# A third tanh tile and a new order of steps in a two-layer image-and-text encoder

### Which function is being tuned?

```python
h = tok(x)                                        # 441 image tokens of 128
h = concatenate([h, txt], axis=1)                 # 518 tokens
h = h + entmax_attention(layernorm(h))            # 8 heads
h = h + dense_experts(layernorm(h))               # 8 experts, all of them, weighted
# additive attention:
xl = layernorm(h); k = xl @ Wx; q = xl @ Wt
t = tanh(q[:, :, None, :] + k[:, None, :, :] + bt)
e = exp(einsum('bijq,qo->bij', t, Wa) + ba[0])
h = h + einsum('bij,bjd->bid', e / (e.sum(-1) + EPS), xl)
h = h + routed_expert(layernorm(h))               # each token by one expert; rows sorted by expert
```

### What does the change do?

The ring of tanh tiles has three tiles. The scratch for dynamic transfers, given where the program is made, is 8192. `PRIORITY` has other numbers, and `work` allows `tanh` of step n once `quad` of step n - 3 is done; both give another order of steps in every call of `batch`. Twenty-three loads of weights and eight stores of ones leave the setup block and are issued on SyncE in the first call with a front part, behind the load of the next image. In the passes at the end VectorE keeps the register with an expert's number for the next pass.

```diff
-TH_RING = 2
+TH_RING = 3
-PRIORITY = {("front", "act"): 225, ("back", "pe"): 125, "st": 250, "weigh": -275, "tanh": 75, "same shape": -50, "k": -275,
-            "y": -275, "quad": -200, ("route", "pe"): -200, "form": -100, ("front", "dve"): -275, "stats": -150,
-            ("back", "act"): -175, "square": -300, "turn": 225, "eval": 300, "gate": 275}
+PRIORITY = {("front", "act"): 125, "st": 300, "weigh": -300, "tanh": -75, "same shape": -175, "quad": -100, "form": 300,
+            ("front", "dve"): -200, "eval": 100, "up": 75, ("mid", "pe"): -200, ("values", "pe"): -250, ("front", "pe"): -125}
...
+        later_loads = [
+            (wout[:], w_out.rearrange("(c p) d -> p c d", p=128)),
+            (wxx[:, 0:U], Wx), (wxx[:, U:2 * U], Wx), (wt[:], Wt),
...
+            (w1[:], W1.rearrange("e d f -> d e f")),
...
+        later_loads += [(w2[:, e], W2[e].rearrange("(c p) d -> p c d", p=128)) for e in range(E)]
+        later_loads += [(x_bins[e * BIN:e * BIN + ROWS, :], ones[:]) for e in range(E)]
...
-                    (wqkv[:], w_qkv), (wout[:], w_out.rearrange("(c p) d -> p c d", p=128)),
-                    (wxx[:, 0:U], Wx), (wxx[:, U:2 * U], Wx), (wt[:], Wt),
...
+                    (wa2[0:U, :], Wa), (wa2[U:2 * U, :], Wa), (wqkv[:], w_qkv),
                 ]
-                loads += [(w2[:, e], W2[e].rearrange("(c p) d -> p c d", p=128)) for e in range(E)]
...
-                sp.wait_ge(ones_made, 1)
-                for e in range(E):
-                    sp.dma_start(x_bins[e * BIN:e * BIN + ROWS, :], ones[:]).then_inc(loaded, 16)
...
                         sp.dma_start(xb[:], x[bass.ds(x_next, 1)].rearrange("o c i j -> (o c) (i j)")).then_inc(x_in, 16)
+                        if not mid:
+                            for dst, src in later_loads:
+                                sp.dma_start(dst, src, allow_slow_non_contiguous=True).then_inc(later_loaded, 16)
...
                         sp.wait_ge(tau_written, 64)
+                        if not mid:
+                            sp.wait_ge(later_loaded, 16 * len(later_loads))
...
+                expert = [None, None]
...
-                        e = dve.value_load(e_tab[0:1, i:i + 1], min_val=0, max_val=E - 1)
+                        e = expert[i % 2] = dve.value_load(e_tab[0:1, i:i + 1], min_val=0, max_val=E - 1)
...
-                        e = dve.value_load(e_tab[0:1, j:j + 1], min_val=0, max_val=E - 1)
+                        e = expert[j % 2]
...
-    nc = bacc.Bacc("TRN2", target_bir_lowering=False, num_devices=1)
+    nc = bacc.Bacc("TRN2", target_bir_lowering=False, num_devices=1, dynamic_dma_scratch_size=8192)
```

More of the change, by code:

```diff
@@ L559, in fusion_kernel @@
         y_full, y_read, y_added = sem("y_full"), sem("y_read"), sem("y_added")
-        loaded, setup_done, zeroed, ones_made, x0_in = sem("loaded"), sem("setup_done"), sem("zeroed"), sem("ones_made"), sem("x0_in")
+        loaded, setup_done, zeroed, later_loaded, x0_in = sem("loaded"), sem("setup_done"), sem("zeroed"), sem("later_loaded"), sem("x0_in")
         vcT_full, tables_ready, box0_step = sem("vcT_full"), sem("tables_ready"), sem("box0_step")
@@ L588, in box_sum @@
                 g.tensor_tensor(sums, sums, r[i - K + 1], ALU.add).then_inc(step, 1)
+        later_loads = [
+            (wout[:], w_out.rearrange("(c p) d -> p c d", p=128)),
+            (wxx[:, 0:U], Wx), (wxx[:, U:2 * U], Wx), (wt[:], Wt),
+            (bt2[0:U, :], bt.rearrange("(u o) -> u o", o=1)), (bt2[U:2 * U, :], bt.rearrange("(u o) -> u o", o=1)),
+            (ba_s[:], ba.rearrange("(o p) -> o p", o=1).broadcast_to([128, 1])),
+            (wr[0][:], Wr), (br_s[32:32 + E, :], br.rearrange("(e o) -> e o", o=1)),
+            (wr[1][:], Wg), (br_s[64:64 + E, :], bg.rearrange("(e o) -> e o", o=1)),
+            (w1[:], W1.rearrange("e d f -> d e f")),
+            (b1_s[:].rearrange("p e c -> p (e c)"), b1.rearrange("e (c p) -> p (e c)", p=128)),
+            (b2_s[:], b2), (c1T[:].rearrange("p e c -> p (e c)"), c1.rearrange("e (c p) -> p (e c)", p=128)),
+        ]
+        later_loads += [(w2[:, e], W2[e].rearrange("(c p) d -> p c d", p=128)) for e in range(E)]
+        later_loads += [(x_bins[e * BIN:e * BIN + ROWS, :], ones[:]) for e in range(E)]
         N_LOADS, SETUP = [0], [0]
@@ L617, in _ @@
                     sp.dma_start(w1b[32 * dj:32 * dj + K, :], tW1[D + dj:D + K * K:K, :]).then_inc(loaded, 16)
-                sp.wait_ge(ones_made, 1)
-                for e in range(E):
-                    sp.dma_start(x_bins[e * BIN:e * BIN + ROWS, :], ones[:]).then_inc(loaded, 16)
-                N_LOADS[0] = 16 * (len(loads) + K + E)
+                N_LOADS[0] = 16 * (len(loads) + K)
                 sp.wait_ge(loaded, N_LOADS[0])
@@ L640, in _ @@
                 done(g.memset(valid[:], 1.0))
-                g.memset(ones[:], 1.0).then_inc(ones_made, 1)
-                pool.wait_ge(ones_made, 1)
+                done(g.memset(ones[:], 1.0))
                 done(g.iota(fill[:], [[BIN, E]], base=ROWS, channel_multiplier=0, allow_small_or_imprecise_dtypes=True))
```

### What did one profiled run look like?

The page is one execution under the profiler, slowest core; times in us unless marked ns, Lnnn a source line. Parts: engine busy times, 40 slices in busy tenths (PEclk is TensorE's granted clock), DMA queues, the critical chain, the costliest instruction groups (busy, mean ns, idle before and its releaser), DMA issues. The chain is left out here.

```text
span 5490.3 us, 110414 instructions
## 1 busy us (share of the span) xinstructions
PE 4832.1 (88%) x41783; PEld 3020.6 (55%) x41783; DVE 3394.1 (62%) x9764; ACT 3803.9 (69%) x6225; POOL 1373.7 (25%) x986
## 2 busy tenths in 40 slices
PE   4678998989898999989898989989898989996657
PEld 2346564655556564646555565646565565654256
DVE  3666576766666675766666676757666666642044
ACT  1322877969596868878686959688696969686912
POOL 2130505041321405050413214050504223030000
PEclk8589999999999999999999999999999999997789
DMA  3000101010000001010100000010100000002011
GB/s 93 23 7 20 42 3 32 17 34 17 30 20 27 23 5 45 3 32 17 34 17 31 20 16 35 4 47 1 34 17 31 20 27 23 12 8 68 1 34 44
DMA packets 74409, 139.20 MB, mean 25 GB/s; under 512 B 16290, under 2 KB 55662, under 8 KB 67566
## 3 DMA queue, kind: packets, MB, share of 16 engines
q1 hardware_dynamic: 70766, 127.30, 7.2%
q0 software_dynamic: 3072, 4.27, 0.3%
HBM read 83.40 MB, written 14.04 MB: 18 GB/s over the span
## 5 line engine op out<-in xcount | busy, mean ns | idle before, releaser
L1300 ACT ACTIVATE arena<-K,Q 128x518 f32<-128x518 f32 x4160 | 2671.0, 718 | 345.0 <-PEq L1735 217.1
L1177 PE MATMUL ps<-arena,wasel 128*32 128x259 f32 x16640 | 1160.9, 400 | 92.4 <-ACT arena L1300 85.1
L1476 DVE BATCH_NORM_STATS2 tally<-arena 104x6 f32<-104x259 f32 x2560 | 904.9, 416 | 292.6 <-ACT arena L1250 290.0
L1250 ACT ACTIVATE arena<-ps,ntau 104x518 f32<-104x518 f32 x1280 | 821.5, 689 | 373.1 <-PE ps L939 327.2
L939 PE MATMUL ps<-arena 64*104 64x259 f32 x5120 | 771.1, 420 | 106.9 <-ACT arena L1250 101.8
L1177 PEld LDWEIGHTS ps<-arena,wasel 128*32 128x32 f32 x16640 | 461.7, 112 | 696.4 <-issue 252.7
L822 POOL TENSOR_TENSOR rstd<-vare,neg_half 104x5 f32<-104x5 f32 x64 | 76.3, 1192 | 2592.3 <-DVE vare L1393 2591.9
L837 POOL TENSOR_SCALAR arena<-arena 104x518 f32<-104x518 f32 x320 | 510.1, 1594 | 614.3 <-DVE arena L1585 612.8
L1585 DVE TENSOR_TENSOR arena<-ps,tau_all 104x518 f32<-104x518 f32 x640 | 416.2, 693 | 397.1 <-PE ps L1079 391.5
L939 PEld LDWEIGHTS ps<-arena 64*104 64x104 f32 x5120 | 431.7, 176 | 411.9 <-issue 246.7
L1153 PE MATMUL ps<-w,arena 128*104 128x128 f32 x5120 | 589.7, 275 | 1.3
(11 more groups left out here) (273 smaller groups left out, 4609.6 us busy)
## 6 DMA issues: line engine op xcount, KB each, us to landing
xb<-in_x SPq DMA_DIRECT2D x17, 2048.0 KB, 8.2
arena<-arena SPq DMA_DIRECT2D x32, 1040.0 KB, 5.9
tau_all<-tau_rows SPq DMA_DIRECT2D x64, 420.9 KB
xb<-x_bins SPq DMA_DIRECT2D x72, 64.0 KB, 1.8
w<-in_L_ffn_W SPq DMA_DIRECT2D x2, 2048.0 KB, 8.5
w<-in_L_ffn_W SPq DMA_DIRECT2D x16, 256.0 KB, 6.9
out<-arena SPq DMA_DIRECT2D x8, 512.0 KB, 3.3
out<-h SPq DMA_DIRECT2D x16, 208.0 KB
```

What stands on the lines that cost most here:

```text
L1177: last = mm(ps[LOGITS][32 * g:32 * g + 32, c, 0:HALF], wasel[:, m, :], th[:, n % TH_RING, N * g + HALF * c:N * g + HALF * c + HALF], start ...
L1250: A(halves(R[:, n % RING_R, :]), P(key)[0:TW, :, 0:HALF], ACT.Relu, bias=ntau[:, hd, t:t + 1]).then_inc(READ(key), 1)
L1300: made = A(th[:, n % TH_RING, N * g:N * g + N], K2[:, 0:N], ACT.Tanh, bias=Q2[:, i:i + 1])
L1476: last = V.bn_stats(tally[:, hh, t, c, :], R[:, slot, HALF * c:HALF * c + HALF])
```

### What were the times without the change?

| what | before |
|---|---|
| median of 3 runs | 5495.57 us (5492.47 to 5503.35) |
| profiled execution: its own time, and its span | 5492.1 us, 5490.3 us |
| TensorE (PE) busy in the span | 4832.1 us (88%) |
| ScalarE (ACT) busy | 3803.9 us (69%) |
| VectorE (DVE) busy | 3394.1 us (62%) |
| GpSimd (POOL) busy | 1373.7 us (25%) |
| PE busy in the 3800 us from 1000 to 4800 us | 3541.8 us |
| ACT busy in the same stretch | 2905.4 us |
| DVE busy in the same stretch | 2559.6 us |
| mean granted TensorE clock of the same stretch | 0.97 |
| tanh (line 1300): 4160 activations | 2671.0 us, 718 ns each |

### Faster or slower?

Faster: a run takes 2.2% less time than it did.

The changed kernel takes 5376.48 us, the median of 4 runs (5372.81 to 5379.05), beside 5497.14 us for the kernel before in the same comparison. The ratio is 0.9779 with a 95% interval of 0.9762 to 0.9796.

A forecast was written before the change was run, and what follows sets the result against it. The prediction took TensorE to bound the loop, busy 3541.8 of 3800 us. Gains in setup, passes and loop, 17 + 8 + 24, made about 49 us, so 5447 us, with a range of 5405 to 5480 us.

The forecast's parts named there:

- the register load in the passes: Passes at the end: dropping the second load of the expert's number, 4.3% of a 290 us chain, was counted at 8 us.
- The setup block: Start of the kernel: with later loads gone, GpSimd's box sums end the block, so the first call starts about 17 us earlier.
- The discount for waits for TensorE: Passes at the end: some of the load's 12 us would turn into waits for TensorE, so 8 us were counted.
- the sum of three stretches: Whole kernel: the time is setup block, loop and passes at the end, with the change acting on each; about 49 us gained.
- The loop: 14 calls bound by TensorE: filling waits that the order makes gains 2 us a call, some 25 to 28 us; uncertain.
- The third tile by itself gives almost nothing: Loop: TensorE waits for a tanh tile only 2.6 us in 1020 us, so about 10 us over the loop at best.
- The halved scratch: Transfers by index: halving the scratch should cost little, as only five such transfers run in each call.

### Why was the prediction wrong?

The forecast was 5447 us, 49 us less; the measured time is 5376.5 us, 121 us less. Two steps of the prediction failed most: the register load in the passes, counted at 8 us, gave 45 us, and the calls ahead of the loop and behind it, for which the sum has no term, gave 39 us and 13 us. So two main causes carry most of the gain. One register load fewer in each of the 72 passes at the end gives 45 us of the 114 us between the two traces, and the new numbers in the priorities give 39 us in the two calls that fill the pipeline. The shorter setup gives 17.5 us, the draining call 12.9 us and the last call 4.2 us; the loop takes 5.0 us back. Putting the second load back alone in the changed kernel took 5428.9 us, with the passes back at 217.7 from 171.4 us. Giving the new numbers to the two filling calls alone, on the kernel before, took 5457.0 us, 0.9950 of the kernel before: 25 us less by the medians, with those calls 36 us shorter in the traces.

- The setup block, priced at 17 us because GpSimd's box sums, which end at 22.0 us, would end the block in place of the last stores at 39.1 us: right. The first scores start 17.5 us earlier, and the moved loads cost the first call nothing that can be seen: 194.2 us with them, 195.7 us with the new numbers but without them.
- The passes, priced at 8 us: the term that was mis-sized, by more than five times. The prediction took the 4.3% that the removed load had in the last chain, as if its neighbour would go on costing its 10.5%. A load of a register runs beside the VectorE instruction ahead of it. With one load, the next instruction starts 0.83 us after the start of the one ahead; with two, 1.45 us after. The instruction ahead lasts 0.69 us, so one load costs 0.14 us beyond its end and the second 0.62 us. Both loads together had 14.8% of 290 us, 43 us, near the 45 us that went away; the one that is left has 1.6% of 286 us, under 5 us. The discount for waits for TensorE was wrong as well: TensorE, busy 158 us of the passes in both kernels, had stood idle 58 us there and now stands idle 11 us. That it is the place, and not the count, was shown by moving the load that is left to the head of the pass, behind a 0.35 us instruction: two loads a pass as in the changed kernel, but 196.7 us for the passes in place of 171.4 us, and 5404.9 us in all.
- The calls ahead of the loop and behind it, not priced at all: "the sum of three stretches" was the step that failed. The numbers in the priorities reorder every call, and the first two, where TensorE is busy 134 of 203 us and 233 of 301 us, had more to win than the loop, where it is busy 3969 of 4253 us. With all else changed but the old numbers kept, these two calls took 201.7 and 303.2 us; with the new ones 194.2 and 270.8 us. The draining call gave 12.9 us more, with both the tile and the numbers at work: 247.2 and 254.4 us in two executions with neither, 255.4 us with the new numbers and two tiles, 241.7 with the old numbers and three, 234.3 with both changed.
- The loop, priced at a gain of 24 us (2 us for each of 14 calls, which would be 28): nothing came of it, 5.0 us more over 14 calls. The wait behind the last normalization did shrink, from 7.1 to 3.1 us for each call, but TensorE's idle time went from 20.3 to 21.9 us for each call (4253.4 less 3968.7 us, and 4258.4 less 3952.2 us, over 14), and the new order has waits of 0.8 to 1.6 us at places where the old one had none.
- "The third tile by itself gives almost nothing": a size read from a row that cannot tell it. TensorE waits for a tanh tile only 2.6 us in 1020 us, but the ring also decides which orders the scheduler may make. With the old numbers the third tile costs 3.3 us for each call of the loop; with the new numbers, going back to two tiles costs 6.2 us for each call, 87 us over the loop and 21 us in the draining call, and the kernel took 5490.17 us, 1.0003 of the kernel before. With two tiles and the new numbers the back part of a call ends last, and TensorE stands idle for its last 7.3 us; with three the back part is done some 10 us before the end, and TensorE stands idle for 2.0 us. The pair of three tiles and new numbers gives 304.2 us, the old pair 303.8 us, so in the loop the third tile does no more than make up for what the new numbers cost there.
- The halved scratch, priced at little: five transfers by index still follow one another at 1.3 us in the changed kernel, 0.30 us behind each other, as before. It was not tried by itself, but the passes are as short with the full scratch (170.5 us), and with the new numbers so is the second call (271.8 us).

What stays open: which of the numbers orders the second call better, and whether its two gains, fewer waits (12.9 us) and the higher clock (17.4 us), depend on one another, as no run changed one without the other. The same order of that call took 293.3 us in one run and 303.2 us in another, at clocks of 0.88 and 0.85. The 4.2 us of the last call have no cause shown: the same code took 228.1 us in another execution. Why three tiles with the old numbers lose 3.3 us a call was not followed further.

### What carries over to other kernels?

A share of a chain prices what stands on it now, not what is left once a neighbour is gone: for work that runs beside an engine, such as register loads, compare its time to the instruction that it hides behind. Here two loads outlasted a 0.69 us instruction by 0.76 us and one by 0.14 us. When a change alters a list of priorities, price every call that the list orders, the ones that run once too, and those with the most idle time first. A buffer that nobody waits for can still be what a new order stands on, so judge the two together.

### What did the runs show of the hardware?

A register load on VectorE's queue is not one instruction but three. The instructions of line 1956 before (ns min/median/max, first and last start us) add up to some 0.52 us:

```profile
L1956 DVEq TENSOR_LOAD <-e_tab x72: 296/304/604, 5282.1 to 5484.1; - x72
L1956 DVEq FUSED_REGOPS  x72: 183/190/190, 5282.4 to 5484.4; - x72
L1956 DVEq SEQ_ASSERT  x72: 23/23/23, 5282.6 to 5484.6; - x72
```

From start to start of VectorE's instructions a second load added 0.62 us. The rows of one pass of the kernel before show the loads one behind the other beside the instruction: it starts at 5381.76 us, the loads at 5381.8 and 5382.4 us, and the addition at 5383.21 us. The Trainium skill's page "Advanced Engine Details and Errata", section "Sequencer Loop", has the sequencer push engine instructions into a queue and start control instructions in its own microcode; the 0.14 us that one load left behind a 0.69 us instruction agree with that. The Trainium skill's page "DMA: Bandwidth & Descriptors", section "Latency and other measured facts", gives `tensor_load` a floor of about 600 ns. Here the TENSOR_LOAD row alone is 304 ns, under that floor, and the measurement decides; only the load with its two other instructions, at 0.62 us from start to start, comes near it.

TensorE's granted clock moved with the order of the steps: 0.86 and 0.93 for the same matmuls of the second call, and 0.85 to 0.88 in all three traces with the old order against 0.91 to 0.93 in the five with the new one. The first call ran at 0.50, which is 1.2 GHz, from 120 to 243 us in the kernel before. In the second call a group of eight score matmuls took 2.06 us from 320 to 334 us before, where the granted clock was 0.50, and 1.13 us from 297 to 337 us after, where the granted clock was 1.00, which is 2.4 GHz.
